# The Toeplitz tiles of a convolution: copied from rows in SBUF in place of eight loads from DRAM

## The chip, the cores and the metric

The program runs on the 8 NeuronCores of one Trainium2 chip (cores 0 to 3 on one die, 4 to 7 on the other). Each core takes 16 of the 64 batches and 16 of the 32 channels; no core waits for another. The time is device microseconds of the slowest core. Three runs of the kernel before took 95.67, 97.0 and 96.79 us, median 96.79 us.

## What is computed

Two residual layers on `x` of 64 batches, 32 channels, 512 values. The first mixes channels by a matrix chosen per batch and runs a gated feed-forward layer with ternary weights. The second, which holds the change, is a causal convolution along the 512 positions followed by a product with values rounded to FP8:

```python
x = x + ffn0(einsum('bct,bcd->bdt', x, W[cond]))        # ffn0: silu(x G) * (x U) D, 512 -> 1792 -> 512
K = 2 * einsum('hn,hnl->hl', Ct, exp(P)).real           # a kernel of 512 values for each channel h
y = irfft(rfft(x, 1024) * rfft(K, 1024))[..., :512]     # causal convolution, channel by channel
y = (y + x * D[:, None]) * (position < length[b])
x = x + fp8(fp8(y)  fp8(w).T)
```

## The kernel before, in words

Each core works on 16 batches x 16 channels = 256 rows of 512 values. The 1792 hidden values come in 14 blocks `j`. TensorE (PE) does for each block the products `ps_gate` and `ps_up` (L935) and, two blocks later, the product back into `acc` (L952); ScalarE (ACT) and VectorE (DVE) form the hidden values, GpSimd (POOL) their low halves, and POOL's queue loads the weights (L329).

The convolution kernel K is computed beside this. PE makes it for all 16 channels in front of the down product of block 8 (L972); ACT copies it out, DVE adds the skip term, ACT and POOL split it into a high and a low half in FP16 (`k_parts`, POOL L356). SyncE (SP) then issues, in the order of its program:

- L312: `k_parts` to the DRAM tensor `kpad`, 2 parts x 16 channels of 640 values (512 values of K, 128 zeros; the zeros are written at the start, L303)
- a wait for that to land (`s_kdr`)
- L318: eight loads into `toep`. Partition p of the tile of a channel gets 512 values that begin at value p of the channel's padded row, so that 128 overlapping stretches of one row of 1280 bytes become a 128 x 512 Toeplitz tile. Each load brings four channels of one part: 512 pieces of 1 KB. Two loads, one for each part, raise the semaphore `s_toep[hs]` of a group `hs` of four channels.
- L321: the stores of the last output rows

`toep` is 4 MB: 2 parts x 16 channels x 128 partitions x 1 KB.

After the last feed-forward block, `x` is scaled by rows and split into FP16 halves `u` (ACT L501, DVE L860). The convolution (L1001) runs over two tiles `tt` of 8 channels, each in two groups `hs = 2 tt + n`, 48 matmuls for each group. Before a tile PE waits for `s_u1` (the halves of `u`), before each group for `s_toep[hs]`. Banks `ps_up` hold groups 0 and 1, `ps_misc` groups 2 and 3. DVE takes each group out of its bank (L808), rounds it to FP8 (L788, L792, L796 and on), PE does the last product (L1017) and DVE and POOL round it again and add `x`; the stores follow. Engines work in program order; only semaphores tie them together.

Of the kernel before, what the change touches and what calls it, by code (L numbers as in the profile page):

```python
# [12 lines left out]
F16 = mybir.dt.float16  # L13
# [9 lines left out]
P = 128  # L23
# [17 lines left out]
B, CH, T, COND, FF, N_STATE = 64 // BATCH_SPLIT, 32, 512, 16, 1792, 64  # L41
H = 32 // CHAN_SPLIT
# [8 lines left out]
L1 = T // L2  # L51
KPAD = T + P
PARTS = 2
PART_PAIRS = [(0, 0), (0, 1), (1, 0)]
HS = 4
NHS = H // HS
# [21 lines left out]
def build_program(nc, x_mix, x_rows, int_in, cond_w, weights, consts, params, w1, out):  # L78
    kpad = nc.dram_tensor("conv_kernel_padded", [PARTS, H, KPAD], F16, kind="Internal")

    with ExitStack() as ctx:
        def sb(name, shape, dt=F32):
            return ctx.enter_context(nc.sbuf_tensor(name, shape, dt))

        def bank(name):
            return ctx.enter_context(nc.psum_tensor(name, [P, 512], F32))

        def sem(name):
            return ctx.enter_context(nc.semaphore(name))
# [44 lines left out]
                              for n in range(2))  # L134
        u = sb("u", [P, PARTS, H, KT, B], F16)
        toep = sb("toep", [P, PARTS, H, T], F16)
        mask = sb("mask", [P, KT, B])
# [26 lines left out]
        k_all = sb("k_all", [L1, H * L2])  # L164
        k_parts = sb("k_parts", [L1, PARTS, H * L2], F16)
        zero_k = sb("zero_k", [H, P], F16)

        acc = [bank(f"acc{n}") for n in range(TILES)]
        pg = [bank(f"ps_gate{n}") for n in range(2)]
# [45 lines left out]
        s_khi = sem("kernel_first_part_ready")  # L215
        s_ksb = sem("kernel_on_chip")
        s_kdr = sem("kernel_in_dram")
        s_toep = [sem(f"toeplitz_loaded{n}") for n in range(NHS)]
        s_um = sem("unscale_ready")
        s_cg = sem("channel_gain_ready")  # L220
# [28 lines left out]
        def half_cols(n):  # L249
            return slice(n * T // 2, (n + 1) * T // 2)  # L250
# [45 lines left out]
        @block.sync  # L296
        def _(sp):
            sp.dma_start(ints[:, :], int_in).then_inc(s_int, 16)
            for g in range(G // 2):
                sp.dma_start(x_in[:, g, :], x_mix[:, g, :]).then_inc(s_x[g], 16)  # L300
            sp.dma_start(const[:, :], consts).then_inc(s_cst, 16)
            sp.wait_ge(s_zk, 1)
            sp.dma_start(kpad[:, :, T:KPAD].rearrange("r h t -> h r t"),  # L303
                         zero_k[:, :].rearrange("h (a t) -> h a t", a=1).to_broadcast([H, PARTS, P])).then_inc(s_kdr, 16)

            sp.wait_ge(s_w[2], 16)
            sp.dma_start(w1_raw[:, :, :], w1).then_inc(s_w1l, 16)
            sp.wait_ge(s_w[8], 16)
            sp.dma_start(xr[:, :, :], x_rows).then_inc(s_xr, 16)

            sp.wait_ge(s_ksb, 1)
            sp.dma_start(kpad[:, :, 0:T].rearrange("r h (a b) -> a (r h) b", b=L2),  # L312
                         k_parts[:, :, :].rearrange("p r (h b) -> p (r h) b", b=L2)).then_inc(s_kdr, 16)
            sp.wait_ge(s_kdr, 32)
            for hs in range(NHS):
                for r in range(PARTS):
                    src = bass.AP(tensor=kpad, offset=(r * H + hs * HS) * KPAD, ap=[[1, P], [KPAD, HS], [1, T]])
                    sp.dma_start(toep[:, r, hs * HS:(hs + 1) * HS, :], src).then_inc(s_toep[hs], 16)  # L318
            for n in range(2):
                sp.wait_ge(s_fin[1][n], 1)  # L320
                sp.dma_start(out[:, 1, half_cols(n)], z[:, 1, half_cols(n)]).then_inc(s_out, 16)  # L321

            sp.wait_ge(s_out, 16 * 3)
# [593 lines left out]
        def _(pe):  # L917
# [72 lines left out]
            def convolve(tt):  # L990

                pe.wait_ge(s_u1, 2 * tt + 2)
                for n in range(2):
                    hs = 2 * tt + n
                    pe.wait_ge(s_toep[hs], 16 * PARTS)
                    ps = conv_banks[hs][:, 0:HS * KT * B].rearrange("p (a h) -> p h a", h=HS)
                    for hn in range(HS):
                        h = hs * HS + hn
                        for d in range(KT):
                            for kp, part in PART_PAIRS:  # L1000
                                last = M(ps[:, hn, d * B:KT * B], toep[:, kp, h, T - (d + 1) * P:T - d * P],  # L1001
                                         u[:, part, h, 0:KT - d, :].rearrange("p c b -> p (c b)"),
                                         start=(d == 0 and (kp, part) == PART_PAIRS[0]),
                                         stop=(d == KT - 1 and (kp, part) == PART_PAIRS[-1]))
                    last.then_inc(s_conv, 1)
# [49 lines left out]
            for tt in range(TILES):  # L1055
                convolve(tt)
# [75 lines left out]
```

## Time and profile before

| | us |
|---|---|
| runs of the kernel before | 95.67, 97.0, 96.79 |
| median | 96.79 |
| span of the profiled execution, slowest core (0) | 92.0 |
| its other cores | 88.8 to 91.9 |
| PE, DVE busy on core 0 | 68.7, 70.7 |

The span runs from the first to the last instruction on a core. The profiled execution's own time is not listed apart from the span; the three runs lie 3.7 to 5.0 us above 92.0 (4.8 us for the median), which is start and end around the instructions.

The page is to be read by stretches. Up to about 29 us the chain that ends last goes through the loads of the weights, up to 60 us through PE's matmuls, and from there through DVE, with PE, ACT and POOL between its steps. The `toep` transfers run from 48.4 us to about 70 us beside all this.

### The profile page before, as it was taken

The page shows a single profiled execution, that of the slowest core. Times are in us where ns is not written, and L with a number is a line of the kernel's source. Part 1 is how long each engine was busy: PE and PEld are TensorE (multiplying, and loading weights), DVE is VectorE, ACT ScalarE, POOL GpSimd, SP SyncE. Part 2 cuts the span into 40 slices and gives each one's busy share as a digit, 9 for nine tenths or more (in the row PEclk, how much of TensorE's full clock was granted, in tenths as well). Part 3 has the DMA queues.
Part 4 walks back from the last instruction along what each step waited for, and adds up shares of the span by engine and source line. Part 5 has one row for each costly group of instructions (what it writes and reads, how often), then busy time and mean ns, then how long its engine had stood idle before and what let it go on. Part 6 is the DMA issues. An engine that isn't in the chain of part 4 may idle for free.

```text
span 92.0 us, 2009 instructions; the slowest of 8 cores (88.8 to 92.0 us)
## 1 busy us (share of the span) xinstructions
PE 68.7 (75%) x777; PEld 65.8 (72%) x777; DVE 70.7 (77%) x188; ACT 29.4 (32%) x64; POOL 41.0 (45%) x64
## 2 busy tenths in 40 slices
PE   5950999599974999999999999892179899640000
PEld 5940988499964999999999999791089799630000
DVE  0690598898999989426999973559994999999950
ACT  0600053332131558526223053087647000332000
POOL 4596001132738556314991459238060056629500
PEclk9999999999999999999999999999755899999655
DMA  1899999999999998999748999999981000000034
GB/s 37 232 129 229 297 303 322 365 316 333 364 302 349 347 358 277 320 314 265 251 44 208 326 240 112 167 387 235 175 254 56 0 0 11 0 0 0 0 109 119
DMA packets 8842, 18.75 MB, mean 204 GB/s; under 512 B 1536, under 2 KB 6016, under 8 KB 8704
## 3 DMA queue, kind: packets, MB, share of 16 engines
q0 software_dynamic: 2160, 11.01, 39.7%
q1 hardware_dynamic: 5952, 6.64, 30.8%
q10 hardware_dynamic: 720, 0.97, 3.2%
q8 instruction: 6, 0.10, 0.4%
q14 instruction: 4, 0.03, 0.1%
HBM read 18.05 MB, written 0.57 MB: 202 GB/s over the span
## 4 chain that ended last, share of the span: by engine, by line
PE 37%; DMA 27%; DVE 22%; POOL 4%; issue 3%; ACT 3%; DVEq 0%
DMA ffn_weights<-weights 24%; PE acc L952 10%; PE ps_gate L935 10%; PE ps_up L935 9%; DVE w_exp L792 4%; PE ps_up L1001 4%; DVE u L860 3%; DMA cond_in<-cond_w 2%; DVE x_in L853 2%; DVE w_exp L796 2%; POOL ffn_weights L329 2%; PE ps_misc L972 2%; DVE x_in L800 2%; DVE x_in L808 2%; ACT u L501 1%
## 5 line engine op out<-in xcount | busy, mean ns | idle before, releaser
L333 POOL TENSOR_TENSOR h_lo<-x_in,h_hi 128x256 fp32r<-128x256 f32 x13 | 11.5, 883 | 26.9 <-ACT h_hi L437 26.9
L952 PE MATMUL acc<-h_hi,ffn_weights 128*128 128x256 f32 x56 | 14.2, 286 | 0.4 <-DVE h_lo L780 0.4
L952 PE MATMUL acc<-h_lo,ffn_weights 128*128 128x256 f32 x56 | 14.0, 283 | 0.0
L437 ACT ACTIVATE h_hi<-x_in 128x256 fp32r<-128x256 f32 x14 | 5.8, 416 | 21.9 <-DVE x_in L549 21.9
L935 PE MATMUL ps_gate<-y_hi,ffn_weights 128*128 128x256 f32 x56 | 9.8, 295 | 2.9 <-DMA ffn_weights<-weights 2.9
L952 PEld LDWEIGHTS acc<-h_hi,ffn_weights 128*128 128x128 f32 x56 | 10.7, 192 | 0.6 <-issue 0.6
L952 PEld LDWEIGHTS acc<-h_lo,ffn_weights 128*128 128x128 f32 x56 | 10.7, 192 | 0.0
L935 PEld LDWEIGHTS ps_gate<-y_hi,ffn_weights 128*128 128x128 f32 x56 | 7.8, 191 | 3.9 <-DMA ffn_weights<-weights 3.6
L549 DVE SCALAR_TENSOR_TENSOR x_in<-ps_up,param,x_in 128x256 f32<-128x256 f32 x14 | 6.8, 482 | 3.9 <-ACT x_in L431 2.0
L935 PE MATMUL ps_up<-y_hi,ffn_weights 128*128 128x256 f32 x56 | 9.0, 283 | 0.0
L935 PE MATMUL ps_up<-y_lo,ffn_weights 128*128 128x256 f32 x56 | 9.0, 283 | 0.0
L935 PE MATMUL ps_gate<-y_lo,ffn_weights 128*128 128x256 f32 x56 | 9.0, 283 | 0.0
L329 POOL DMA_DIRECT2D ffn_weights<-weights x13 | 7.9, 622 | 0.0
L935 PEld LDWEIGHTS ps_up<-y_lo,ffn_weights 128*128 128x128 f32 x56 | 7.7, 192 | 0.0
L935 PEld LDWEIGHTS ps_up<-y_hi,ffn_weights 128*128 128x128 f32 x56 | 7.7, 192 | 0.0
L935 PEld LDWEIGHTS ps_gate<-y_lo,ffn_weights 128*128 128x128 f32 x56 | 7.7, 191 | 0.0
L372 POOL TENSOR_TENSOR x_in<-x_in,w_exp 128x256 f32<-128x256 f32 x5 | 3.7, 734 | 8.6 <-DVE w_exp L796 8.6
L431 ACT ACTIVATE x_in<-ps_gate,param 128x256 f32<-128x256 f32 x14 | 6.5, 463 | 2.9 <-PE ps_gate L935 2.8
L979 PE MATMUL ps_gate<-ones 128*128 128x128 bf16 x81 | 6.4, 250 | 1.0 <-POOL ones L376 1.0
L979 PEld LDWEIGHTS ps_gate<-ones 128*128 128x128 bf16 x81 | 5.9, 115 | 1.0 <-POOL ones L376 1.0
L1001 PEld LDWEIGHTS ps_up<-u,toep 128*128 128x128 f16 x96 | 5.9, 135 | 1.0 <-issue 1.0
L1001 PE MATMUL ps_up<-u,toep 128*128 128x64 f16 (+3 forms) x96 | 5.9, 254 | 0.8 <-issue 0.8
(156 smaller groups left out, 139.8 us busy)
## 6 DMA issues: line engine op xcount, KB each, us to landing
ffn_weights<-weights POOLq DMA_DIRECT2D x13, 768.0 KB, 12.8
toep<-conv_kernel_padded SPq DMA_DIRECT2D x8, 512.0 KB, 12.0
w_raw<-w SPq DMA_DIRECT2D x1, 1024.0 KB, 10.9
x_in<-x_mix SPq DMA_DIRECT2D x2, 256.0 KB, 5.7
x_in<-x_mix ACTq DMA_DIRECT2D x2, 256.0 KB, 6.0
ffn_weights<-weights POOLq DMA_DIRECT2D x1, 512.0 KB, 8.7
x_residual<-x_rows SPq DMA_DIRECT2D x1, 512.0 KB, 7.2
ffn_weights<-weights POOLq DMA_DIRECT2D x1, 256.0 KB, 11.1
```

What stands on the lines that cost most here:

```text
L329: pool.dma_start(w_all[:, j, :, :], weights[:, j, :, :]).then_inc(s_w[j], 16)
L333: nc.gpsimd.tensor_tensor(h_lo[:, j % HBUFS, :], act_h[:, j % HBUFS, :], h_hi[:, j % HBUFS, :].bitcast(F32), ALU.subtract).then_inc(s_hlo, 1)
L372: nc.gpsimd.tensor_tensor(zv, zv, qv, ALU.add).then_inc(s_pq, 1)
L431: A(act_h[:, j % HBUFS, :], pg[j % 2][:, 0:ROWS], ACT.Silu, scale=gate_sc[:, j:j + 1]).then_inc(s_silu, 1)
L437: A(h_hi[:, j % HBUFS, :], act_h[:, j % HBUFS, :], ACT.Copy).then_inc(s_hhi, 1)
L549: V.scalar_tensor_tensor(act_h[:, j % HBUFS, :], pu[j % 2][:, 0:ROWS], up_sc[:, j:j + 1], act_h[:, j % HBUFS, :], ALU.mult, ALU.mult).then ...
L792: return mark(V.tensor_scalar(qv.bitcast(I32), zv.bitcast(I32), EXP_MASK, None, ALU.bitwise_and))
L860: V.tensor_tensor(u_chunks(1, tt, n), scaled_chunks(tt, n), u_chunks(0, tt, n), ALU.subtract).then_inc(s_u1, 1)
L935: last = M(ps[:, 0:ROWS], w[:, j, k, :], (y_hi, y_lo)[part][:, k, :], start=(part == 0 and k == 0), stop=(part == 1 and k == KT - 1))
L952: last = M(acc_chunk(c), down_w[:, j, c * P:(c + 1) * P], h[:, j % HBUFS, :], start=(j == 0 and part == 0 and first), stop=(j == NJ - 1 an ...
L979: M(ps[:, 0:P], ones[:, :], ones[:, :], start=True, stop=True)
L1001: last = M(ps[:, hn, d * B:KT * B], toep[:, kp, h, T - (d + 1) * P:T - d * P], u[:, part, h, 0:KT - d, :].rearrange("p c b -> p (c b)"), s ...
```

## The change

`kpad` is written as before. Then one load brings its 32 rows (2 parts x 16 channels) into `k_row`, one row of 1280 bytes on every fourth partition. SP waits for it, and then issues 32 transfers from SBUF to SBUF: each reads 128 overlapping stretches of 1 KB from one row, which lies on one partition, and writes the 128 partitions of that channel's tile. A group's semaphore now counts eight transfers, and PE's wait is raised to that. The order is channel by channel, both parts of each, so that the rows are read from partitions 0, 64, 4, 68, 8, 72 and on.

```diff
+ROW_STEP = P // (PARTS * H)
+        k_row = sb("k_row", [P, KPAD], F16)
+        s_krow = sem("kernel_rows_loaded")
             sp.wait_ge(s_kdr, 32)
-            for hs in range(NHS):
+            sp.dma_start(k_row[0:P:ROW_STEP, :], kpad[:, :, :].rearrange("r h t -> (r h) t")).then_inc(s_krow, 16)
+            sp.wait_ge(s_krow, 16)
+            for h in range(H):
                 for r in range(PARTS):
-                    src = bass.AP(tensor=kpad, offset=(r * H + hs * HS) * KPAD, ap=[[1, P], [KPAD, HS], [1, T]])
-                    sp.dma_start(toep[:, r, hs * HS:(hs + 1) * HS, :], src).then_inc(s_toep[hs], 16)
+                    row = k_row[(r * H + h) * ROW_STEP:(r * H + h) * ROW_STEP + 1, 0:1]
+                    src = bass.AP(tensor=row.tensor, offset=row.offset, ap=[[KPAD, 1], [1, P], [1, T]])
+                    sp.dma_start(toep[:, r, h, :], src).then_inc(s_toep[h // HS], 16)
...
-                    pe.wait_ge(s_toep[hs], 16 * PARTS)
+                    pe.wait_ge(s_toep[hs], 16 * PARTS * HS)
```

The only engine whose order changes is SP, between the write of `kpad` and the stores of the output. Before (`128x4x512` is a transfer's shape: partitions, channels, values):

```order
5 L307 DMA w_raw<-w 128x2048
6 L309 DMA x_residual<-x_rows 128x1024
7 L312 DMA conv_kernel_padded<-k_parts 16x32x32
8 L318 DMA toep<-conv_kernel_padded 128x4x512 x8
9 L321 DMA out_rows<-x_in 128x256 x2
```

and with the change:

```order
5 L310 DMA w_raw<-w 128x2048
6 L312 DMA x_residual<-x_rows 128x1024
7 L315 DMA conv_kernel_padded<-k_parts 16x32x32
8 L318 DMA k_row<-conv_kernel_padded 32x640
9 L324 DMA toep<-k_row 128x1x512 x32
10 L327 DMA out_rows<-x_in 128x256 x2
```

One transfer of 32 rows has come in ahead of the tiles, and 32 transfers of 128 KB stand where eight of 512 KB stood. Nothing else on SP moves.

## Rows read from the trace of the kernel before

**Rows 1.** Cores view: span and mean granted clock of cores.

```profile
core 0: 92.0 us, clock 0.929
core 1: 91.9 us, clock 0.892
core 2: 88.8 us, clock 0.911
...
core 5: 91.6 us, clock 0.924
```

**Rows 2.** Chain that ended last, core 0: start us, length us, engine and line.

```profile
6.66 22.10 DMA ffn_weights<-weights
...
71.04 2.37 DVE u L860 x2
```

**Rows 3.** Timeline of SP, core 0: start us, length us, line, transfer, count.

```profile
1.18 0.90 SPq L300 DMA_DIRECT2D x_in<-x_mix  x2
...
46.22 0.33 SPq L312 DMA_DIRECT2D conv_kernel_padded<-k_parts  x1
48.40 12.17 SPq L318 DMA_DIRECT2D toep<-conv_kernel_padded  x8
87.96 0.83 SPq L321 DMA_DIRECT2D out_rows<-x_in  x2
```

**Rows 4.** Timeline of SP, core 0: the last of the eight loads.

```profile
57.13 3.44 SPq L318 DMA_DIRECT2D toep<-conv_kernel_padded  x1
```

**Rows 5.** DMA issues, core 0: the same load by itself.

```profile
toep<-conv_kernel_padded SPq DMA_DIRECT2D x1, 512.0 KB, 13.2
```

**Rows 6.** Timeline of PE, core 0: the convolution's two tiles.

```profile
67.15 5.94 PE L1001 MATMUL ps_up<-u,toep 128*128 128x64 f16 x96 [0.78 <-issue]
73.46 3.83 PE L1001 MATMUL ps_misc<-u,toep 128*128 128x64 f16 x96 [0.38 <-DVE u L860]
```

**Rows 7.** Timeline of SP, core 5.

```profile
46.17 0.33 SPq L312 DMA_DIRECT2D conv_kernel_padded<-k_parts  x1
52.21 14.49 SPq L318 DMA_DIRECT2D toep<-conv_kernel_padded  x8
```

**Rows 8.** Waits of core 5: us in total, times, longest.

```profile
PE ps_misc L1001 <- DMA toep<-conv_kernel_padded: 2.1, 2, 1.3
```

**Rows 9.** Stretches, core 0: us; PE, PEld, DVE, ACT, POOL busy; clock, DMA share, GB/s.

```profile
50.60:54.00 3.40, 3.40 (x31) 3.40 (x30) 3.36 (x4) 0.78 (x3) 1.27 (x2) 1.00 1.08 343
54.00:60.00 6.00, 5.59 (x53) 5.38 (x52) 3.08 (x8) 1.45 (x4) 3.64 (x4) 1.00 0.98 142
60.00:63.60 3.60, 2.75 (x45) 2.33 (x42) 2.66 (x6) 2.66 (x8) 2.37 (x3) 1.00 1.12 331
63.60:67.20 3.60, 0.45 (x4) 0.21 (x5) 3.46 (x5) 2.26 (x3) 0.45 (x1) 0.74 1.04 174
67.20:70.40 3.20, 3.20 (x50) 3.20 (x51) 2.06 (x3) 2.43 (x2) 1.51 (x1) 0.50 0.59 196
```

**Rows 10.** DMA queues, core 0, 54 to 60 us: packets, MB, share of 16 engines.

```profile
q1 hardware_dynamic: 867, 0.85, 98.5%
```

**Rows 11.** DMA issues, core 0: queue, count, KB each, median us from issue to landing.

```profile
toep<-conv_kernel_padded SPq DMA_DIRECT2D x8, 512.0 KB, 12.0
...
out_rows<-x_in SPq DMA_DIRECT2D x2, 128.0 KB, 2.3
...
conv_kernel_padded<-k_parts SPq DMA_DIRECT2D x1, 32.0 KB, 2.2
```

**Rows 12.** Timeline of DVE, core 0: the last group leaves its bank.

```profile
77.82 0.41 DVE L808 TENSOR_TENSOR x_in<-ps_misc,w_exp 128x256 f32<-128x256 f32 x1
```

**Rows 13.** Timeline of core 5: the last two groups on PE, the last on DVE.

```profile
72.88 1.98 PE L1001 MATMUL ps_misc<-u,toep 128*128 128x64 f16 x48 [0.85 <-DMA toep<-conv_kernel_padded]
...
76.13 2.00 PE L1001 MATMUL ps_misc<-u,toep 128*128 128x64 f16 x48 [1.27 <-DMA toep<-conv_kernel_padded]
78.16 0.42 DVE L808 TENSOR_TENSOR x_in<-ps_misc,w_exp 128x256 f32<-128x256 f32 x1 [1.23 <-PE ps_misc L1001]
```

## What is predicted, before the result

> **What bounds the kernel now.** I read the cores view first: core 0 is the slowest with a span of 92.0 us, core 1 is level with it, core 5 is 0.4 us shorter [rows 1]. The chain that ended last on core 0 goes through the weights' loads, then PE, and around the convolution through DVE: it enters the second tile by the halves of `u`, not by `toep` [rows 2]. So on this core the Toeplitz transfers are off the path. The timelines give their slack. SP writes `kpad` at 46.22, it has landed at 48.40, when the first load goes out [rows 3]; the last load is issued at 57.13 and lands 13.2 us later, at 70.3 [rows 4, 5]. PE starts the first tile at 67.15 and the second at 73.46 [rows 6]; a tile has two groups, so groups 0 to 3 are wanted at 67.15, about 70.1 (half of 5.94 us later), 73.46 and about 75.4 (half of 3.83 us later). Group 3 has 5 us to spare on core 0. On core 5 it has none: there the write of `kpad` takes 6.0 us to land (46.17 to 52.21) [rows 7], and PE waits 2.1 us in all for `toep` [rows 8].
>
> The stretches show how those 4 MB move: at 343 and 331 GB/s in some, at 142 and 174 GB/s in others, while the share of the DMA engines stays near 1 [rows 9]. Over 54 to 60 us, the slowest, the busy share is that of SP's queue alone, since the last weights have come [rows 10]; so the engines stand in the 1 KB reads themselves. All 16 of them read the same few kilobytes, four rows of 1280 bytes at a time. That is the row that bears most on the change, which narrows the source further: from four rows in DRAM to one row on one partition.
>
> **The change, part by part.**
>
> *Removed:* eight loads of 512 KB. No wait on core 0 goes with them. On core 5 at most 2.1 us do [rows 8], but core 5 stands only 0.4 us behind core 0, so the slowest core gains nothing in this execution. Where another execution has a core like 5 as its slowest, the gain is bounded by those 2.1 us; below nothing it cannot go.
>
> *Added, the row load:* 32 rows, 40 KB, from DRAM, and a wait of SP on it ahead of all tiles. The nearest row is the write of `kpad`, 32 KB in 2.2 us [rows 11]; on core 5 a transfer of that kind took 6.0 us [rows 7]. I take 2.2, so tiles start at 50.6 on core 0 and 54.4 on core 5. Up to 6.0 is the bound. Behind SP's wait stand only the tiles themselves and the output's stores, which are due at 87.96 [rows 3].
>
> *Added, issue:* 32 transfers for eight. Two issues in a row took 0.90 us [rows 3], 0.45 each, so 14.4 us. If nothing else held them, the last would be issued at 65.0 on core 0 and land 2.3 us later (a store of 128 KB, [rows 11]), at 67.3: 8 us before it is wanted. Group 0, the first eight, would be there at 56.5. Issue is covered by the feed-forward blocks and the scaling of rows; without that cover it would be 14.4 less the 12.17 us that SP spends on the eight now [rows 3].
>
> *Changed, the source:* 4,194,304 bytes come out of one partition at a time (32 pieces of work of 131,072 bytes). No row shows such a read, so it is bounded from both sides. Upper end of the rate: the fast stretch, 343 GB/s [rows 9], 12.2 us, less than issue; it costs nothing. Lower end: each of the 16 DMA engines fills its own sixteenth of the partitions, so the fast stretch is 343/16 = 21.4 GB/s for each sixteenth. If a single partition gives no more than that to all 16 readers together, and rows are served one after another, a transfer takes 131,072/21.4 = 6.1 us and the 32 take 196 us.
>
> The value that I take is that of the slow stretch, 142 GB/s over 54 to 60 us [rows 9]. It is the nearest row, because it is the same pieces of 1 KB with the same fault: sixteen readers at one small source. The new source is narrower for each transfer, which speaks for less; but SP has several transfers outstanding (each load lands 12.0 us after its issue at a median, while all eight are issued in 12.17 [rows 3, 11]), consecutive ones read from different partitions, and an engine that is through early goes on to the next row, which speaks for more than one partition at work at a time. So 4,194,304/142 = 29.5 us.
>
> The Trainium skill, "SBUF — State Buffer", Door 1: The DMA port swizzle, says that the DMA side of SBUF has 16 ports and that four neighbouring partitions share one, measured at 27.6 GB/s. By that the 32 transfers would take about 152 us if only one row were read at a time, an estimate from that page, and the time would be near 225 us. No row here reads so, and the sum above does without it.
>
> *PE's wait:* the count is raised; no instruction is added. Behind it stand all later matmuls of PE, and behind those DVE's L808 and everything to the end.
>
> **The sum.** Core 0: tiles from 50.6, all landed at 80.1, 4.7 us after group 3 is wanted. PE then does 48 matmuls; having waited it may be at the lower clock, where half of 5.94 us is 3.0 [rows 6]. (The clock stood at 0.50 in the stretch of the first tile, after a stretch in which PE was busy 0.45 of 3.60 us [rows 9].) From DVE's taking of the last group to the end is 92.0 - 77.82 = 14.2 us [rows 1, 12], and in that stretch every step waits for the one before it. 80.1 + 3.0 + 14.2 = 97.3. Core 5: tiles from 54.4, landed at 83.9; + 3.0 + (91.6 - 78.16) = 100.3 [rows 1, 13]. The slowest core decides, and how late its `kpad` lands differs by execution; I take the middle, 98.8, that is 6.8 over the span of 92.0. The median of the runs, 96.79, is 4.8 above that span; I add the same, and get **103.6 us**.
>
> **The rivals.**
>
> *The transfers are hidden* (chance 0.27). SBUF gives the row to many readers as well as the fast stretch does. For it: DRAM's slow stretches may be DRAM's own, and gone with it. Then issue sets the pace and all four groups are early; core 0 is as it was, core 5 loses its 2.1 us. 96.8 us, from 95.5 to 98.7. The line between this and my forecast is a rate of about 4.19 MB in 24.8 us (50.6 to 75.4), 170 GB/s on core 0, somewhat more on a core whose row load is late. The Trainium skill, "SBUF — State Buffer", Summary: rules for kernel authors, would have 436 GB/s for SBUF to SBUF; by it the 32 transfers take an estimated 9.6 us and this rival holds.
>
> *A gain that can be measured* (0.03). The place is PE's wait before group 3 on cores like 5. It decides where such a core is the slowest by its wait; the price is at most those 2.1 us [rows 8], and 96.8 - 2.1 = 94.7 us. Against it: two cores without any need of `toep` on their path stand at 92.0 and 91.9 [rows 1].
>
> *One row at a time* (0.18). The 16 engines stay in step on one partition, and a transfer's rate is that of the partition. At the lower end, 21.4 GB/s, tiles land at 50.6 + 196 = 246.6 and the end is 246.6 + 17.2 + 4.8 = 269 us; with two or three rows at work at once, 43 to 64 GB/s, 171 to 138 us. For it: every engine's share of a transfer has the same partition as its source, and in order. Against it: nothing keeps the engines in step after the first rows. The page's port of 27.6 GB/s is this rival with its price at 225.
>
> *The forecast* (0.52): 85 to 170 GB/s, some four to eight rows at work. At 85 the tiles take 49.3 us, and core 0 ends at 117.1, core 5 at 120.2 by the sum above; with 4.8 that is up to 125, and from 98.7.
>
> **How the numbers follow.** The predicted time is that of the forecast, 103.6. About 2% is what a measurement of this kernel can tell from no change, 94.9 to 98.7 us. Faster is the one rival, 0.03. Within 2% is the hidden case, 0.27. Slower is the forecast and one row at a time, 0.70. The range leaves out one row at a time and the gain, 0.21 together: 95.5 to 124 us.
>
> **What the changed profile would show.** The row load lands some 2 to 6 us after its issue; were it much later, a term is missing. SP's 32 issues begin 0.45 us apart; a total far above 14.4 us says that the queue is full and the transfers are slow. The time from issue to landing of a 128 KB transfer: near 2.3 us would mean hidden, ten and more the forecast. GB/s between the row load and the last landing: above 170 the forecast is wrong, below 85 the rival of one row at a time holds. Waits of PE at the convolution should name `toep`, longest for the last groups, and DVE's L808 should wait for PE; if PE waits most ahead of group 0 and little later, the transfers are slow only at the start. What follows L808 should be as long as now, about 14 us. If the time is within 2%, the GB/s row says whether SBUF's rate or the slack was misjudged.

## The result and the profile after

The changed kernel takes 151.44 us (median of 5 runs, 150.76 to 152.0) against 96.79 us (5 runs, 95.67 to 98.78), 1.56 times as long by the medians. The ratio with its interval is 1.5825 (1.5706 to 1.5945). Ratios of this kind, here and below, compare only the executions in the chip's faster state, so they can differ a little from the quotient of the medians. The forecast was 103.6 us, in a range of 95.5 to 124. It is slower, as forecast, but by 56%, not 7%.

The page of core 7, the slowest in the profiled execution, shows where: the span in 40 slices of 3.7 us (PE, DVE, granted clock, DMA share, in tenths).

```profile
span 148.9 us, 2034 instructions; the slowest of 8 cores (142.4 to 148.9 us)
...
PE   7369999999999998900017000260004400059400
...
DVE  1814888999769974797001600032000200005993
...
PEclk9999999999999999996555555577555555556975
DMA  4799999995999925677777777877777777600003
```

PE and DVE are busy up to slice 17, some 63 us; then come four short bursts with nothing between them, while the DMA engines go on until the last of them. The chain that ended last says what they do (start, length, what; 31 steps of SP, of which the first four and the last one stand here):

```profile
46.63 6.91 DMA conv_kernel_padded<-k_parts
53.55 2.08 DMA k_row<-conv_kernel_padded
55.65 0.49 SPq L324
56.18 0.59 SPq L324
56.81 2.20 SPq L324
59.05 4.47 SPq L324
...
121.72 1.98 SPq L324
123.75 8.21 DMA toep<-k_row
132.00 3.40 PE ps_misc L1007 x48
135.42 0.42 DVE x_in L814
```

The path left the weights, PE and DVE [rows 2] and went over to SP's queue: from the third on SP needs about 2.2 us for each issue, not 0.5, as if it had to wait until an earlier transfer has made room, and the last one lands at 132.0. The four bursts of PE are the four groups of the convolution, each waiting for its eight transfers (timeline of PE):

```profile
77.71 3.36 PE L1007 MATMUL ps_up<-u,toep 128*128 128x64 f16 x48 [11.04 <-DMA toep<-k_row]
95.85 3.31 PE L1007 MATMUL ps_up<-u,toep 128*128 128x64 f16 x48 [14.78 <-DMA toep<-k_row]
113.81 3.36 PE L1007 MATMUL ps_misc<-u,toep 128*128 128x64 f16 x48 [14.66 <-DMA toep<-k_row]
132.00 3.38 PE L1007 MATMUL ps_misc<-u,toep 128*128 128x64 f16 x48 [14.82 <-DMA toep<-k_row]
```

Beside [rows 6], where two groups ran back to back in 5.94 and 3.83 us, there are 11 to 15 us of idle time ahead of each; the lengths of 3.3 to 3.4 us go with the lower clock (5 in most of the slices above). The stretches (us; PE, PEld, DVE, ACT, POOL busy; clock, DMA share, GB/s) and the issues answer to [rows 9, 11]:

```profile
70.00:132.00 62.00, 10.03 (x145) 9.78 (x145) 6.50 (x13) 1.07 (x1) 2.90 (x4) 0.53 0.73 57
```

```profile
toep<-k_row SPq DMA_DIRECT2D x32, 128.0 KB, 7.8
```

57 GB/s, steadily, in place of 142 to 343; 131,072 bytes / 57 GB/s = 2.3 us for each transfer. With 7.8 us from issue to landing, 7.8/2.3 = 3.4 transfers are on their way at a time, on average. Counted one by one in the trace, four are under way, the new one with them, at the start of every issue from the fourth on, on all eight cores.

### The profile page after: what moved, and what is told of

Its sections match the earlier page's. It is cut to its first block, busy times and chain, and to the rows that moved or that the text cites. A ratio compares the mean times of both kernels' runs of the same rounds, so it can differ in the third digit from the quotient of the medians.

```text
span 148.9 us, 2034 instructions; the slowest of 8 cores (142.4 to 148.9 us)
## 1 busy us (share of the span) xinstructions
PE 75.2 (51%) x777; PEld 72.4 (49%) x777; DVE 69.7 (47%) x188; ACT 29.1 (20%) x64; POOL 40.8 (27%) x64
## 4 chain that ended last, share of the span: by engine, by line
SPq 45%; DVE 20%; DMA 17%; PE 8%; issue 3%; POOL 2%; ACT 2%; DVEq 0%; ACTq 0%
SPq L324 45%; DMA toep<-k_row 6%; DMA x_in<-x_mix 5%; DMA conv_kernel_padded<-k_parts 5%; DVE x_in L555 3%; PE ps_misc L1007 2%; PE acc L932 2%; PE ps_misc L932 2%; DVE w_exp L798 1%; POOL k_parts L362 1%; DMA k_row<-conv_kernel_padded 1%; DVE w_exp L802 1%; DVE x_in L806 1%; PE ps_gate L941 1%; ACT w_raw L473 1%
## 5 line engine op out<-in xcount | busy, mean ns | idle before, releaser
L1007 PE MATMUL ps_misc<-u,toep 128*128 128x64 f16 (+3 forms) x96 | 6.7, 268 | 29.5 <-DMA toep<-k_row 29.5
L1007 PEld LDWEIGHTS ps_misc<-u,toep 128*128 128x128 f16 x96 | 6.6, 145 | 29.7 <-DMA toep<-k_row 14.9
L1007 PE MATMUL ps_up<-u,toep 128*128 128x64 f16 (+3 forms) x96 | 6.7, 267 | 25.8 <-DMA toep<-k_row 25.8
L1007 PEld LDWEIGHTS ps_up<-u,toep 128*128 128x128 f16 x96 | 6.5, 144 | 26.1 <-DMA toep<-k_row 14.9
L814 DVE TENSOR_TENSOR x_in<-ps_misc,w_exp 128x256 f32<-128x256 f32 x2 | 0.9, 426 | 32.8 <-PE ps_misc L1007 32.8
L958 PE MATMUL acc<-h_hi,ffn_weights 128*128 128x256 f32 x56 | 14.2, 286 | 0.5 <-DVE h_lo L786 0.5
L528 ACT ACTIVATE x_in<-acc,scales 128x256 f32<-128x256 f32 x2 | 0.9, 475 | 67.5 <-PE acc L1023 67.5
L814 DVE TENSOR_TENSOR x_in<-ps_up,w_exp 128x256 f32<-128x256 f32 x2 | 0.8, 424 | 26.3 <-PE ps_up L1007 26.3
```

Source lines behind the costliest of these rows:

```text
L814: return mark(V.tensor_tensor(halves(z, tt)[n], conv_banks[2 * tt + n][:, 0:HS * KT * B].rearrange("p (a h) -> p a h", h=HS), halves(unsca ...
L958: last = M(acc_chunk(c), down_w[:, j, c * P:(c + 1) * P], h[:, j % HBUFS, :], start=(j == 0 and part == 0 and first), stop=(j == NJ - 1 an ...
```

## The experiments

Three readings of the 57 GB/s stood open: one partition serves its 16 readers slowly and too few rows are at work at a time (A); a small transfer costs SP's queue 2.2 us whatever it reads (B); the 16 engines stay in step (C). Beside them the row load with its wait may be a part of the loss. Each kernel ran beside the kernel before on the same chip; that took 94.3 to 94.6 us there, so only ratios and differences (the changed kernel: 54.7 us over before) are compared with the runs above.

**32 transfers from DRAM (`e1_dram32`).** The count alone, from the kernel before:

```diff
-            for hs in range(NHS):
+            for h in range(H):
                 for r in range(PARTS):
-                    src = bass.AP(tensor=kpad, offset=(r * H + hs * HS) * KPAD, ap=[[1, P], [KPAD, HS], [1, T]])
-                    sp.dma_start(toep[:, r, hs * HS:(hs + 1) * HS, :], src).then_inc(s_toep[hs], 16)
+                    src = bass.AP(tensor=kpad, offset=(r * H + h) * KPAD, ap=[[1, P], [1, T]])
+                    sp.dma_start(toep[:, r, h, :], src).then_inc(s_toep[h // HS], 16)
...
-                    pe.wait_ge(s_toep[hs], 16 * PARTS)
+                    pe.wait_ge(s_toep[hs], 16 * PARTS * HS)
```

> The 32 transfers of 128 KB alone, read from DRAM as before, with no rows in SBUF. Theory A (one partition serves its 16 readers at about 30 GB/s and SP keeps only about four transfers in flight, so that few partitions are at work): the source is wide again, transfers go out 0.45 to 1 us apart and move at the 150 to 340 GB/s of before, time 95 to 99 us. Theory B (a transfer of 128 KB costs SP's queue about 2.2 us, whatever it reads): the last tile lands near 48 + 32 x 2.2 = 119 us, time near 140 us.

Measured: 93.79 us against 94.60, ratio 0.9978 (0.9929 to 1.0028): no difference. In the timeline of SP the 32 issues take 19.2 us, and in the issues each lands 6.4 us after its issue (core 7):

```profile
49.48 19.18 SPq L318 DMA_DIRECT2D toep<-conv_kernel_padded  x32
```

```profile
toep<-conv_kernel_padded SPq DMA_DIRECT2D x32, 128.0 KB, 6.4
```

With 0.6 us from issue to issue that is ten or so on their way at a time. B falls, for transfers out of DRAM: neither their number nor their size costs the kernel any time. Each transfer here reads one row in place of four, and the tiles come no slower for it: on core 7 the last one lands 25.3 us after the first issue, in the kernel before 27.1 us after it.

**All from one partition (`e3_one_row`).**

```diff
-                    row = k_row[(r * H + h) * ROW_STEP:(r * H + h) * ROW_STEP + 1, 0:1]
+                    row = k_row[0:1, 0:1]
```

> All 32 transfers read the row on partition 0 (every tile gets the first channel's row). Theory A: one partition for all, 131,072 bytes at about 31 GB/s, 4.2 us apart, the last lands near 54 + 134 = 188 us, time near 208 us. Theory B: 2.25 us apart as in the changed kernel, time near 151 us.

Measured: 235.79 us (one run). Stretch and issue of core 2:

```profile
60.00:190.00 130.00, 13.34 (x195) 12.50 (x192) 14.90 (x26) 7.77 (x12) 7.24 (x8) 0.53 0.81 27
```

```profile
toep<-k_row SPq DMA_DIRECT2D x32, 128.0 KB, 18.6
```

One partition gives 27 GB/s to all 16 engines together, 4.9 us for a transfer; A had put 4.2 us, and 208 us for the whole. B falls within SBUF too: the same 32 transfers of the same size now take twice as long. The Trainium skill, "SBUF — State Buffer", Door 1: The DMA port swizzle, gives 27.6 GB/s for one port; the row agrees, for reads.

**Rows on neighbouring partitions (`e5_neighbours`).** 32 rows on partitions 0 to 31, in the order of issue:

```diff
-            sp.dma_start(k_row[0:P:ROW_STEP, :], kpad[:, :, :].rearrange("r h t -> (r h) t")).then_inc(s_krow, 16)
-            sp.wait_ge(s_krow, 16)
+            for r in range(PARTS):
+                sp.dma_start(k_row[r:PARTS * H:PARTS, :], kpad[r, :, :]).then_inc(s_krow, 16)
+            sp.wait_ge(s_krow, 32)
...
-                    row = k_row[(r * H + h) * ROW_STEP:(r * H + h) * ROW_STEP + 1, 0:1]
+                    row = k_row[PARTS * h + r:PARTS * h + r + 1, 0:1]
```

> The changed kernel with its 32 rows on partitions 0 to 31 in the order of issue, in place of every fourth partition in another order (the rows come by two loads for that). Four transfers that follow each other now read four neighbouring partitions. Theory A1 (what serves 26 GB/s is shared by four neighbouring partitions): transfers in flight mostly share it, 4 to 5 us apart, the last lands near 195 us, time 205 to 225 us. Theory A2 (the limit is the single partition's): 2.25 us apart as in the changed kernel, time near 151 us.

Measured: 212.68 us (one run), 31 GB/s (core 0):

```profile
60.00:180.00 120.00, 12.43 (x179) 11.58 (x176) 14.34 (x23) 6.92 (x10) 7.21 (x8) 0.54 0.77 31
```

Four rows on four partitions in a row are hardly better than one row (A1). So what gives 27 GB/s is shared by neighbouring partitions. The Trainium skill, "SBUF — State Buffer", Door 1: The DMA port swizzle, puts four neighbouring partitions on one port. This run agrees, though it does not tell how far such a group reaches. The spread over every fourth partition in the changed kernel already brought 31 to 57.

**More rows on their way (`e6_two_queues`).** SP issues groups 0 and 1, ACT groups 2 and 3 after its last half of `u`:

```diff
-            for h in range(H):
+            for h in range(H // 2):
...
                 first_part(TILES - 1, n)
+            act.wait_ge(s_krow, 16)
+            for h in range(H // 2, H):
+                for r in range(PARTS):
...
+                    act.dma_start(toep[:, r, h, :], src).then_inc(s_toep[h // HS], 16)
```

> The changed kernel with groups 2 and 3 issued by ACT after its last half of u (near 68 us), SP issuing groups 0 and 1 only. Theory A (few rows at work, because SP has only about four transfers of this kind in flight): while both queues run, up to twice as many rows are at work and the rate goes from 58 towards 90 to 115 GB/s; SP is done near 95, ACT near 105 us, time 120 to 130 us. Theory C (the 16 engines move in step whatever is queued): 58 GB/s in all, the last lands near 131 us as in the changed kernel, time near 150 us.

Measured: 134.74 us (one run), 40.5 us over before, 14 less than the changed kernel, and 5 us more than A had at its upper end. Stretches of core 4 with SP alone, both queues, ACT alone:

```profile
60.00:70.00 10.00, 3.80 (x58) 3.17 (x56) 8.88 (x14) 6.38 (x11) 4.33 (x4) 0.91 0.75 61
76.00:96.00 20.00, 3.21 (x48) 3.14 (x48) 3.19 (x5) 0.00 (x0) 0.00 (x0) 0.59 0.83 91
104.00:112.00 8.00, 2.58 (x47) 2.48 (x45) 3.65 (x8) 0.00 (x0) 3.02 (x4) 0.71 0.77 61
```

The rate goes from 61 to 91 GB/s while two queues hold transfers, and back. C falls: the engines are not held to one pace; what was short is rows on their way. While both queues hold transfers, 131,072 bytes / 91 GB/s = 1.44 us for each, and they land some 8.5 us after their issue, so about six are on their way. The Trainium skill, "DMA: Bandwidth & Descriptors", Issuing engines are not separate DMA queues, says that issuing from several engines saves only issue time. Here it gave half as much bandwidth again, with about six transfers on their way in place of 3.4.

**Halves (`e9_halves`).** Is it the number of transfers that SP's queue bounds, or of pieces? Each transfer as two of 64 partitions:

```diff
-                    src = bass.AP(tensor=row.tensor, offset=row.offset, ap=[[KPAD, 1], [1, P], [1, T]])
-                    sp.dma_start(toep[:, r, h, :], src).then_inc(s_toep[h // HS], 16)
+                    for n in range(2):
+                        src = bass.AP(tensor=row.tensor, offset=row.offset + n * P // 2, ap=[[KPAD, 1], [1, P // 2], [1, T]])
+                        sp.dma_start(toep[n * P // 2:(n + 1) * P // 2, r, h, :], src).then_inc(s_toep[h // HS], 16)
...
-                    pe.wait_ge(s_toep[hs], 16 * PARTS * HS)
+                    pe.wait_ge(s_toep[hs], 16 * PARTS * HS * 2)
```

> Each of the 32 transfers of the changed kernel is issued as two of 64 partitions, 64 KB (64 in all, two in a row from the same partition). What bounds the rows in flight on SP? Theory D1 (a number of transfers, about four): four halves are two rows, fewer partitions at work, the rate falls from 58 to 35 to 45 GB/s and the last lands at 147 to 175 us, time 165 to 195 us. Theory D2 (a number of pieces, so that eight halves are in flight): the same rows as before, 58 GB/s, time near 151 us, a half landing every 1.1 us.

Measured: 166.65 us (one run), 72.1 us over before; core 5, stretch and issues:

```profile
60.00:140.00 80.00, 12.85 (x184) 11.91 (x181) 14.34 (x23) 7.24 (x11) 7.22 (x8) 0.55 0.70 49
```

```profile
toep<-k_row SPq DMA_DIRECT2D x64, 64.0 KB, 5.8
```

65,536 bytes / 49 GB/s = 1.34 us for a half, so 5.8/1.34 = 4.3 on their way. From one partition it was 18.6/4.9 = 3.8, in the changed kernel 3.4. So it is nearer to a number of transfers, about four, than to a number of pieces, which would have meant some seven halves (D1 in the main; 49 GB/s is above the 35 to 45 that it expected). Why out of DRAM ten are on their way on the same queue and out of SBUF four, no run here tells.

**A wide source (`e4_wide_source`, `e8_sixteen_copies`).** If the narrow source is the cause, widening it has to bring the time back. In the first, the rows are loaded four times over onto 128 partitions and each partition reads its own (the tiles are not shifted). In the second the values are right: 16 partitions hold all 32 rows, copy `a` shifted by 8a, where the weights of blocks 0 to 5 were.

```diff
 e4
...
+            sp.dma_start(k_row[:, :], bass.AP(tensor=kpad, offset=0, ap=[[0, P // (PARTS * H)], [KPAD, PARTS * H], [1, KPAD]])).then_inc(s_krow, 16)
...
-                    src = bass.AP(tensor=row.tensor, offset=row.offset, ap=[[KPAD, 1], [1, P], [1, T]])
-                    sp.dma_start(toep[:, r, h, :], src).then_inc(s_toep[h // HS], 16)
+                    sp.dma_start(toep[:, r, h, :], k_row[:, 0:T]).then_inc(s_toep[h // HS], 16)
 e8
+COPIES, COPY_STEP, LENT = 16, 7, 6
+CSHIFT = P // COPIES
+CROW = T + CSHIFT
...
+            sp.wait_ge(s_down, LENT)
+            sp.dma_start(copies[0:(COPIES - 1) * COPY_STEP + 1:COPY_STEP, :, :],
+                         bass.AP(tensor=kpad, offset=0, ap=[[CSHIFT, COPIES], [KPAD, PARTS * H], [1, CROW]])).then_inc(s_krow, 16)
...
+                    row = copies[0:1, r * H + h, 0:1]
+                    src = bass.AP(tensor=row.tensor, offset=row.offset, ap=[[COPY_STEP * row.ap[0][0], COPIES], [1, CSHIFT], [1, T]])
```

> The 32 transfers within SBUF read from 128 partitions, each its own row (rows loaded four times over; the tiles are not shifted). Theory A: no partition is crowded, transfers 0.45 to 0.6 us apart, all landed by about 75 us, time 95 to 99 us. Theory B, or a slow path within SBUF: still 2.2 us apart, time near 150 us.

> Right values from a wide source: each of 16 partitions (0, 7, 14 and on to 105) holds all 32 rows, copy a shifted by 8a values, in the place of weights that are used up; each of the 32 transfers then reads 16 partitions, 8 pieces from each. Theory A: transfers go out about 0.64 us apart, as with the source of 128 partitions, and follow the load of the copies (532 KB, some 3 to 6 us); the last lands near 77 us, time 96 to 99 us. If reads within SBUF were slow for another reason than the single partition: 2.2 us apart, time near 150 us.

Measured: 99.93 us (two runs, 98.68 and 101.17) against 94.60, and 100.3 us (four runs) against 94.27, ratio 1.0655 (1.0566 to 1.0744). Of the 54.7 us that the changed kernel lost, all but 5 to 6 are back, while the tiles are written to the same places as before: the loss lay at the source. Timeline of SP, a stretch, time to landing and a wait of PE of the second (core 2):

```profile
48.81 0.68 SPq L321 DMA_DIRECT2D ffn_weights<-conv_kernel_padded  x1
55.55 23.62 SPq L328 DMA_DIRECT2D toep<-ffn_weights  x32
```

```profile
57.00:79.00 22.00, 13.92 (x213) 13.07 (x212) 15.44 (x25) 7.78 (x12) 8.00 (x9) 0.82 0.56 178
```

```profile
toep<-ffn_weights SPq DMA_DIRECT2D x32, 128.0 KB, 2.3
```

```profile
PE ps_misc L1011 <- DMA toep<-ffn_weights: 5.3, 2, 3.6
```

Now issue sets the pace: 0.60 us for most, 23.6/32 = 0.74 us a transfer with a few longer ones, at 178 GB/s; the load of the copies takes 6.7 us to land (48.81 to 55.5). Both medians are above the 95 to 99 and 96 to 99 us expected, and above the kernel before: tiles start later, 32 issues out of SBUF take longer than those of [rows 3], and PE waits 5.3 us for groups 2 and 3.

**The row load alone (`e2_row_load`, `e2b_row_load`).** The load of the 32 rows and SP's wait for it, and then the eight loads from DRAM as before:

```diff
+            sp.dma_start(k_row[0:P:ROW_STEP, :], kpad[:, :, :].rearrange("r h t -> (r h) t")).then_inc(s_krow, 16)
+            sp.wait_ge(s_krow, 16)
...
```

> The row load and SP's wait for it alone; the tiles then come from DRAM by eight loads as before. Both theories: the tiles start 3 to 4 us later (the row load landed 3.2 to 4.3 us after its issue in the changed kernel) and land as much later; cores whose last groups had up to 5 us to spare lose little, those with none lose it all: 97 to 101 us. If the row load were a large part of the loss, it would be over 105 us.

> The row load and SP's wait alone once more, with the eight loads from DRAM, for an interval: tiles start 3 to 4 us later, PE waits for groups 2 and 3 on more cores; 1 to 4% slower than before. The price of the row load in the sum of the prediction was 2.2 us at the tiles and none at the end of core 0.

Measured: 97.78 us (4 runs) against 94.60, and 97.56 us (6 runs) against 94.27. There is no interval for these; the medians are some 3 us apart, the shortest runs less than 2 (95.1 against 93.32, 95.03 against 93.39). So the price of the row load is not settled, but it is a small part of the 54.7 us at most. The row load lands 4.5 and 2.0 us after its issue on the slowest core of each.

**No shift (`e7_no_shift`).** Every piece from the start of its row:

```diff
-                    src = bass.AP(tensor=row.tensor, offset=row.offset, ap=[[KPAD, 1], [1, P], [1, T]])
+                    src = bass.AP(tensor=row.tensor, offset=row.offset, ap=[[KPAD, 1], [0, P], [1, T]])
```

> The changed kernel with every piece read from the start of its row: the tiles hold 128 equal rows, the shift by two bytes from piece to piece is left out. If reading from an odd start costs the row's partition extra, the transfers come closer than 2.25 us (1.8 to 2.1), time 137 to 148 us; if only the crowding at the partition counts, 2.25 us apart and near 151 us.

Measured: 148.08 us (one run), 53.6 us over before, where the changed kernel was 54.7 over. Core 2 of this kernel, and then core 2 of the changed kernel in the same stretch:

```profile
60.00:120.00 60.00, 11.06 (x158) 10.29 (x155) 13.55 (x22) 5.97 (x6) 6.42 (x7) 0.58 0.82 61
60.00:120.00 60.00, 12.89 (x187) 12.04 (x184) 14.45 (x24) 7.38 (x12) 7.24 (x8) 0.57 0.79 59
```

The eight cores move 60 to 62 GB/s here, those of the changed kernel 59 to 63 in this stretch. Starts two bytes apart cost nothing that these runs show; the crowding at the source is what counts.

No kernel here is faster than the one before; the nearest, the 32 transfers from DRAM, is the same.

## Why the prediction was wrong

*What bounded the kernel before* is borne out as far as the runs go: on core 0 the tiles were off the path, and 32 transfers in place of the eight left the time as it was (`e1_dram32`). That taking the eight away gives nothing back, no run shows by itself.

*The step that failed is the rate of the new source.* It was bounded from 21.4 to 343 GB/s, and 142 was taken, the slow stretch of DRAM reads [rows 9], as the nearest row. Measured are 57 GB/s. Tiles took 131.95 - 55.65 = 76.3 us on core 7, not 29.5. The row of DRAM reads was taken because it was thought to have the same fault, sixteen readers at one small source. `e1_dram32` speaks against that: one row for each transfer in place of four was no slower there. What made the DRAM stretches slow stays open. The lower bound was near (27 GB/s from one partition, against 21.4), but its reason, a sixteenth of the written partitions for each engine, no run tested. The thought that several rows would be at work was sound. What it had wrong is how many: the prediction read "several transfers outstanding" off 12.0 us to landing and 12.17 us of issue for eight loads [rows 3, 11], which are loads out of DRAM of four times the size, and let the forecast have four to eight rows at work. About 3.4 transfers are on their way, and 57/27 = 2.1 partitions' worth at work. The two go together by an estimate: an uncrowded transfer of this size lands 2.3 us after its issue (`e8_sixteen_copies`), so of the 7.8 us some 5.5 are left for reading at a crowded partition, and 5.5/2.3 = 2.4 transfers are in that part at a time.

The prediction had priced two or three rows at work within the rival "one row at a time", at 138 to 171 us, and gave it 0.18; the measured 151.4 lies in that. The price fits, the reason does not: that rival held the 16 engines in step on one partition, and 57 GB/s is twice what one partition gives. The range left it out. A sign misled as well: "ten and more" us from issue to landing was to mean the forecast, and the far slower kernel shows 7.8, because SP holds back the next issue and so keeps the time to landing short.

*The tail* came out near. From the last landing to the end of the span, 131.95 to 148.9, is 16.95 us; predicted were 17.2. In part two misses cancel: the 48 matmuls took 3.4 us, not 3.0, and from DVE's L814 (L808 before) to the end it is 13.5, not 14.2. PE's waits named `toep`, as forecast. But "longest for the last groups" was wrong: 11.0, 14.8, 14.7, 14.8 us, since every group had waited for the same eight transfers.

*The row load* was taken at 2.2 us with 6.0 as its bound: 2.08 us on core 7, 3.2 to 5.2 on the others, within the bound. Tiles began at 55.65 on core 7, past the 50.6 to 54.4 of the sum, since there `kpad` took 6.9 us to land (46.63 to 53.53).

*Issue* was taken at 0.45 us each. Out of SBUF it is more even with nothing crowded, 0.74 in the kernel with 16 copies. From 50.6 on, 32 of these and 2.3 us to landing end at 76.5, an estimate, a little after 75.4, when group 3 is wanted; so the hidden case would have come late as well, and both wide sources came out some 6% slower.

*What lies around the span* was taken as 4.8 us, a median of runs less the span of one. The profiled execution of the changed kernel took 150.76 us with a span of 148.9: 1.9 us. The 4.8 held the difference between two executions too. With the measured terms, all of this one execution, the sum is 55.65 + 76.3 + 16.95 + 1.9 = 150.8, so no other term is missing.

## What to carry to other kernels

Before a source is moved from DRAM into SBUF, ask on how many partitions it lies: one partition served all 16 DMA engines with 27 GB/s here, 131,072 bytes in 4.9 us, and its neighbours added little (31 GB/s). Rows far apart help only as far as transfers are on their way together, and that number is to be read from transfers of the same kind: time to landing over time from landing to landing. Where bounds lie a factor of sixteen apart, the range has to reach as far as they do unless a row of the same mechanism closes it.

## What was not expected of the hardware

- About four transfers out of SBUF are on their way on one queue (3.4 to 4.3 on average, at 1.34 to 4.9 us each, at 64 KB and at 128 KB); out of DRAM about ten of 128 KB. Why they differ stays open.
- A second queue raised the rate of these reads from 61 to 91 GB/s.
